# A third of the low halves moved to GpSimd, and the first tile's sums carried over by a masked product of keys and values

**Trace summary.** How to read it: one execution, slowest core, us unless ns; L and a number is a source line. 1 busy time by engine, 2 the same in 40 slices (tenths; PEclk the granted TensorE clock), 3 DMA queues, 4 the chain that set the end, 5 groups by cost and what they waited for, 6 DMA issues and landing times.

```text
span 350.5 us, 8932 instructions
## 1 busy us (share of the span) xinstructions
PE 334.9 (96%) x2441; PEld 299.0 (85%) x2441; DVE 319.0 (91%) x574; ACT 272.2 (78%) x773; POOL 208.9 (60%) x226
## 2 busy tenths in 40 slices
PE   8999868899999999999999999999998999999995
PEld 3888334799999999999999899999997788877875
DVE  5999999999999999999899899998969899988665
ACT  2997956968887888787787688879986878876751
POOL 3899102854334666766767688778877378864110
PEclk9999989999999999999999999999999999999999
DMA  5893794355444555555556654655542002220102
GB/s 163 231 286 68 228 416 138 103 148 144 121 145 137 155 157 151 163 155 155 156 158 166 175 150 137 173 167 153 135 109 77 7 16 54 61 54 30 33 30 60
DMA packets 47119, 47.02 MB, mean 134 GB/s; under 512 B 8528, under 2 KB 35312, under 8 KB 46816
## 3 DMA queue, kind: packets, MB, share of 16 engines
q1 hardware_dynamic: 42032, 37.23, 35.4%
q0 software_dynamic: 4320, 8.86, 9.9%
q10 hardware_dynamic: 720, 0.38, 0.5%
HBM read 32.88 MB, written 13.50 MB: 132 GB/s over the span
## 4 chain that ended last, share of the span: by engine, by line
PE 67%; DVE 18%; POOL 6%; issue 4%; DMA 3%; ACTq 1%; ACT 0%; SPq 0%; POOLq 0%; DVEq 0%
PE banks L571 17%; PE banks L582 17%; PE banks L708 7%; PE banks L709 7%; POOL qk_exp L516 3%; PE banks L555 2%; PE banks L790 2%; DVE x_sb L873 2%; DVE stats L287 2%; DVE qk_exp L404 2%; DVE qkv L404 1%; PE banks L375 1%; DMA qk_exp<-expert_rows,ranki 1%; PE banks L1057 1%; POOL rstd L298 1%
## 5 line engine op out<-in xcount | busy, mean ns | idle before, releaser
L499 POOL DMA_INDIRECT xg<-xn_rows,slot_tok x71 | 76.6, 1079 | 74.8 <-PE banks L555 38.7
L599 ACT ACTIVATE xT<-banks,b1T 128x128 f32<-128x128 f32 x284 | 81.7, 375 | 17.2 <-PE banks L571 16.5
L516 POOL DMA_INDIRECT qk_exp<-expert_rows,ranki x64 | 75.1, 1173 | 19.1 <-issue 18.4
L571 PE MATMUL banks<-xgT,w 128*128 128x128 f32 x568 | 75.4, 276 | 0.2 <-ACT xgT L591 0.2
L582 PE MATMUL banks<-w_sb,xT 128*128 x568 | 75.2, 275 | 0.1
L582 PEld LDWEIGHTS banks<-w_sb,xT 128*128 128x128 f32 x568 | 71.0, 191 | 0.5 <-issue 0.3
L571 PEld LDWEIGHTS banks<-xgT,w 128*128 128x128 f32 x568 | 69.0, 192 | 0.6 <-issue 0.6
L720 DVE TENSOR_TENSOR cq<-banks,phi 128x1152 f32<-128x1152 f32 x32 | 43.2, 1351 | 8.0 <-PE banks L709 7.3
L692 DVE TENSOR_TENSOR low<-outer,high 128x1152 fp32r<-128x1152 f32 x32 | 43.5, 1359 | 1.7 <-ACT high L686 1.7
L729 DVE TENSOR_REDUCE late<-cq 128x144 f32<-128x1152 f32 x32 | 43.0, 1344 | 0.1
L686 ACT CAST high<-outer 128x1152 fp32r<-128x1152 f32 x32 | 37.0, 1157 | 7.0 <-DVE outer L675 5.6
(11 more groups left out here) (216 smaller groups left out, 686.7 us busy)
## 6 DMA issues: line engine op xcount, KB each, us to landing
w<-in_L_ffn_W SPq DMA_DIRECT2D x71, 256.0 KB
expert_rows<-ye SPq DMA_DIRECT2D x71, 64.0 KB
expert_rows<-x_sb SPq DMA_DIRECT2D x2, 2048.0 KB, 10.4
x_sb<-in_L_attn_x SPq DMA_DIRECT2D x8, 256.0 KB, 4.0
xn_rows<-xn_all SPq DMA_DIRECT2D x8, 256.0 KB, 2.9
w_sb<-in_L_ffn_W SPq DMA_DIRECT2D x8, 256.0 KB, 4.0
out<-outer SPq DMA_DIRECT2D x7, 256.0 KB, 2.4
xg<-xn_rows,slot_tok POOLq DMA_INDIRECT x71
```

The source lines that it names most:

```text
L499: pool.indirect_dma_start(out=xg[n][:, :], out_offset=None, in_=xn_dram, in_offset=bass.IndirectOffsetOnAxis(ap=slot_tok[:, j:j + 1], axis ...
L516: pool.indirect_dma_start(out=y_moe[:, i, k, :], out_offset=None, in_=y_dram, in_offset=bass.IndirectOffsetOnAxis(ap=ranki[:, 0, k, i:i + ...
L571: last = nc.tensor.matmul(slot_bank(j)[:, c * P:(c + 1) * P], w1[n][:, c * P:(c + 1) * P], xgT[p][:, :], start=True, stop=True)
L599: last = nc.scalar.activation(hidT[p][:, c, :], slot_bank(j)[:, c * P:(c + 1) * P], ACT.Gelu_apprx_tanh, bias=b1T[:, ds(e * NC + c, 1)])
```

**Timings so far.**

| what | us | share of the span |
|---|---|---|
| median of 3 runs | 353.04 | |
| the profiled execution | 352.59 | |
| its span | 350.5 | 100% |
| TensorE busy (PE) | 334.9 | 96% |
| VectorE busy (DVE) | 319.0 | 91% |
| ScalarE busy (ACT) | 272.2 | 78% |
| GpSimd busy (POOL) | 208.9 | 60% |
| granted TensorE clock, mean | 0.995 | |

**Task.**

```python
# L0_attn: 16 heads of 8; q, k rotated, then elu(.) + 1
def step(carry, qkv):
    K_sum = K_sum + k_t
    KV = KV + k_t[..., :, None] * v_t[..., None, :]
    num = einsum('bhd,bhde->bhe', q_t, KV)
    den = maximum(einsum('bhd,bhd->bh', q_t, K_sum), 1e-6)
    return (K_sum, KV), num / den[..., None]
# x = x + L0_attn(xn) + L0_ffn(xn)      (L0_ffn: 8 experts, the best 2 of each token)
# xn = layernorm(x)
# x = x + L1_attn(xn) + L1_ffn(xn)      (full linear attention, gated feed-forward)
```

**Modification.** VectorE's subtraction for low stops after 768 of 1152 columns in every tile but the first; GpSimd does the last 384 (`attn_low_third`), once for each of 31 tiles, in its program order right after the gather issued in the slot of the tile before, and after that tile's running sums. TensorE's running sums no longer add the first tile's halves. Instead it multiplies the first tile's keys with its values (128 and 16 columns), VectorE masks the result by head (`attn_mask_KV`), TensorE transposes the second tile's queries, ScalarE copies them, TensorE multiplies them with the masked matrix (144 columns), and ScalarE puts the result beside the products as a ninth addend of the reduction of the second tile. Three semaphores of the layer norm become one for each layer.

```diff
@@ -175,8 +175,9 @@
     w_raw = outer[0][:, 0:8 * P].rearrange("p (n c) -> p n c", c=P)
     tri_r = sbuf("tri_r", [P, P], f32r)
     ones_r = sbuf("ones_r", [P, P], f32r)
-    cq = sbuf("cq", [P, HED])[:, :]
-    cq4 = cq.rearrange("p (e h d) -> p e h d", e=E9, d=DH)
+    DK = DH + 1
+    cq = sbuf("cq", [P, E9 * H * DK])[:, :]
+    cq4 = cq.rearrange("p (e h d) -> p e h d", e=E9, d=DK)
     phi_all = sbuf("phi", [P, 2 * 2 * 2 * D])
     phib = [phi_all[:, p * 4 * D:(p + 1) * 4 * D].rearrange("p (t c) -> p t c", t=2) for p in range(2)]
...
@@ -224,6 +225,8 @@
+    KV0 = w_in[:, 0:DA]
+    qT = w_in[:, DA:DA + P]
     bias_raw = late[:, 0:NBIAS]
     gate_row = xn_all[:, 2:4, :, :].rearrange("p n c f -> p (n c f)")
     gate_parts = gate_row.bitcast(f32r).rearrange("p (a c s e) -> p a c s e", a=NT, c=2, s=2)
...
@@ -577,6 +581,7 @@
         pe.wait_ge(gelu_ready, j + 1)
         if not from_(j, 1):
             pe.wait_ge(w2_in, 16 * NE)
+        attn_beside(pe, j, slot_bank(j))
         y = slot_bank(j)[:, 0:D]
         for c in range(NC):
             last = nc.tensor.matmul(y, hidT[p][:, c, :], w2_sb[:, ds(e * NC + c, 1), :],
...
@@ -603,6 +608,7 @@
     def out_copy(act, base, s):
         j, n = slot(base, s), s % NX
         act.wait_ge(down_ps, j + 1)
+        attn_beside_scalar(act, j, slot_bank(j))
         if from_(j, NX):
             act.wait_ge(ye_out[n], (base // NX + s // NX) * 16)
         nc.scalar.copy(ye[n][:, :], slot_bank(j)[:, 0:D]).then_inc(ye_ready, 1)
...
@@ -660,6 +666,8 @@
         if b >= 1:
             act.wait_ge(high_ready, b * 2 - 1 + r)
             act.wait_ge(low_ready, b * 2 - 1 + r)
+            if b * 2 + r > 2:
+                act.wait_ge(low_third, b * 2 - 2 + r)
         nc.scalar.copy(outer_of(r)[:, DH, :, :], phib[p][:, r, D:2 * D].rearrange("p (h d) -> p h d", d=DH)
                        ).then_inc(den_ready, 1)
...
@@ -670,6 +678,8 @@
         if from_(b, 1):
             v.wait_ge(high_ready, b * 2 - 1 + r)
             v.wait_ge(low_ready, b * 2 - 1 + r)
+            if b * 2 + r > 2:
+                v.wait_ge(low_third, b * 2 - 2 + r)
         if r == 0:
             v.wait_ge(phi_ready, b + 1)
         nc.vector.tensor_tensor(outer_of(r)[:, 0:DH, :, :],
...
@@ -682,16 +692,74 @@
         act.wait_ge(outer_ready, i + 1)
         act.wait_ge(den_ready, i + 1)
         if from_(b, 2 - r):
-            act.wait_ge(cum_ps, b * 2 - (0 if r else 2))
+            act.wait_ge(cum_ps, b * 2 - (0 if r else 3))
         nc.scalar.copy(high[kept(r, p)], outer[r]).then_inc(high_ready, 1)
     def attn_low(v, b, r, p):
         v.wait_ge(high_ready, b * 2 + r + 1)
         n = kept(r, p)
-        nc.vector.tensor_tensor(low[n], outer[r], high[n].bitcast(f32), ALU.subtract).then_inc(low_ready, 1)
+        cols = slice(0, HED if b * 2 + r == 0 else THIRD)
+        nc.vector.tensor_tensor(low[n][:, cols], outer[r][:, cols], high[n].bitcast(f32)[:, cols], ALU.subtract
+                                ).then_inc(low_ready, 1)
+
+    def attn_low_third(pool, i):
+
+
+        b, r = i // 2, i % 2
+        n = kept(r, b % 2)
+        pool.wait_ge(high_ready, i + 1)
+        if r == 1 and 1 <= b <= B - 2:
+            pool.wait_ge(phi_ready, b + 2)
+        pool.wait_ge(low_ready, i + 1)
+        pool.wait_ge(cum_ps, i)
+        nc.gpsimd.tensor_tensor(low[n][:, THIRD:HED], outer[r][:, THIRD:HED], high[n].bitcast(f32)[:, THIRD:HED],
+                                ALU.subtract).then_inc(low_third, 1)
     NBANK, EB = 3, E9 // 3
+    NEXT = 512 + H
+    first_sums = ps_all[:, EB * D:EB * D + DA]
+    THIRD = 2 * EB * D
+
+    def attn_KV(pe, b):
+
+
+        pe.wait_ge(phi_ready, b + 1)
+        k = phib[b % 2][:, 0, D:2 * D]
+        nc.tensor.matmul(first_sums[:, 0:D], k, qkv3[:, 2 * b, 2 * D:3 * D], start=True, stop=True)
+        nc.tensor.matmul(first_sums[:, D:DA], k, ones_r[:, 0:H].bitcast(f32), start=True, stop=True).then_inc(KV_ps, 1)
+
+    def attn_mask_KV(v, b):
+
+        v.wait_ge(KV_ps, b + 1)
+        nc.vector.tensor_tensor(KV0.rearrange("p (e h) -> p e h", h=H), first_sums.rearrange("p (e h) -> p e h", h=H),
+                                const("head_mask")[:, P:P + H].unsqueeze(1).broadcast_to([P, E9, H]), ALU.mult
+                                ).then_inc(KV_ready, 1)
+
+
+    QT_AT = [0] + [SUMS_AT[2 * b - 1] for b in range(1, B)]
+    REST_AT = [SUMS_AT[0] + 1] + [SUMS_AT[2 * b] for b in range(1, B)]
+
+    def attn_beside(pe, j, bank):
+
+        if j in QT_AT:
+            b = QT_AT.index(j)
+            pe.wait_ge(phi_ready, b + 1)
+            nc.tensor.transpose(bank[:, D:2 * D], phib[b % 2][:, 1, 0:D], ident)
+        if j in REST_AT:
+            b = REST_AT.index(j)
+            pe.wait_ge(KV_ready, b + 1)
+            pe.wait_ge(qT_ready, b + 1)
+            nc.tensor.matmul(bank[:, D:D + DA], qT, KV0, start=True, stop=True)
+
+    def attn_beside_scalar(act, j, bank):
+        if j in QT_AT:
+            nc.scalar.copy(qT, bank[:, D:2 * D]).then_inc(qT_ready, 1)
+        if j in REST_AT:
+            b = REST_AT.index(j)
+            if b >= 1:
+                act.wait_ge(sums_ready, 2 * b)
+            nc.scalar.copy(cq4[:, :, :, DH], bank[:, D:D + DA].rearrange("p (e h) -> p e h", h=H)).then_inc(rest_put, 1)
     def attn_cumsum(pe, b, r, p):
...
@@ -700,13 +768,20 @@
         if from_(i, 1):
             pe.wait_ge(cq_ready, i)
         pe.wait_ge(low_ready, i + 1)
-        parts = [(tri_r, kept(r, p))] + ([(ones_r, kept(0, p))] if r else [])
+        at = kept(r, p)
+        if i >= 1:
+            pe.wait_ge(KV_ready, 1 + i // 2)
+        if i == 0:
+            attn_KV(pe, 0)
+        if r == 1 and till(b, B - 2):
+            attn_KV(pe, b + 1)
         for n in range(NBANK):
             cols = slice(n * EB * D, (n + 1) * EB * D)
-            o = ps[n][:, 0:EB * D]
-            for m, (w, at) in enumerate(parts):
-                nc.tensor.matmul(o, w[:, :], high[at][:, cols], start=(m == 0), stop=False)
-                last = nc.tensor.matmul(o, w[:, :], low[at][:, cols], start=False, stop=(m == len(parts) - 1))
+            o = ps_all[:, n * NEXT:n * NEXT + EB * D]
+            if n == NBANK - 1 and i >= 1:
+                pe.wait_ge(low_third, i)
+            nc.tensor.matmul(o, tri_r[:, :], high[at][:, cols], start=True, stop=False)
+            last = nc.tensor.matmul(o, tri_r[:, :], low[at][:, cols], start=False, stop=True)
         last.then_inc(cum_ps, 1)
     def attn_apply(v, b, r, p):
...
@@ -716,17 +791,20 @@
         if from_(i, 1):
             v.wait_ge(sums_ready, i)
         q = phib[p][:, r, 0:D]
-        cum = ps_all[:, 0:NBANK * 512].rearrange("p (n c) -> p n c", n=NBANK)[:, :, 0:EB * D]
-        nc.vector.tensor_tensor(cq.rearrange("p (n e c) -> p n e c", n=NBANK, c=D),
-                                cum.rearrange("p n (e c) -> p n e c", c=D),
-                                q.unsqueeze(1).unsqueeze(1).broadcast_to([P, NBANK, EB, D]), ALU.mult
-                                ).then_inc(cq_ready, 1)
+        cum = ps_all[:, 0:NBANK * NEXT].rearrange("p (n c) -> p n c", n=NBANK)[:, :, 0:EB * D]
+        nc.vector.tensor_tensor(cq.rearrange("p (n e h d) -> p n e h d", n=NBANK, h=H, d=DK)[:, :, :, :, 0:DH],
+                                cum.rearrange("p n (e h d) -> p n e h d", h=H, d=DH),
+                                q.rearrange("p (h d) -> p h d", d=DH).unsqueeze(1).unsqueeze(1)
+                                .broadcast_to([P, NBANK, EB, H, DH]), ALU.mult).then_inc(cq_ready, 1)
     def attn_sums(v, i, r):
         v.wait_ge(cq_ready, i + 1)
         if i >= 2 and r == 0:
             v.wait_ge(y_ready, i // 2)
-        nc.vector.tensor_reduce(sums[:, r, :, :].rearrange("p h e -> p e h"), cq4, AX.X, ALU.add).then_inc(sums_ready, 1)
+        if r == 1:
+            v.wait_ge(rest_put, i // 2 + 1)
+        nc.vector.tensor_reduce(sums[:, r, :, :].rearrange("p h e -> p e h"), cq4[:, :, :, 0:DK if r else DH], AX.X, ALU.add
+                                ).then_inc(sums_ready, 1)
     def attn_reciprocal(v, b):
...
@@ -1491,6 +1569,8 @@
             for j in range(NS):
                 if j + AHEAD < NS:
                     gather(pool, j + AHEAD)
+                if j in SUMS_AT[0:NT - 1]:
+                    attn_low_third(pool, SUMS_AT.index(j) + 1)
                 for q, at in enumerate(Y_AT):
                     if j == at:
                         gathers_y(pool, q, 1)
...
@@ -1776,6 +1856,10 @@
                 attn_apply(v, b, r, p)
                 if till(b, B - 2):
                     attn_outer(v, b + 1, r, 1 - p)
+                if i == 0:
+                    attn_mask_KV(v, 0)
+                if r == 1 and till(b, B - 2):
+                    attn_mask_KV(v, b + 1)
                 attn_sums(v, i, r)
                 if r == 1:
                     attn_reciprocal(v, b)
```

(31 more changed lines are left out.)

**Estimate beforehand.** GpSimd was taken to bound the stretch with the second kind of gather: some 9 us growth there, less about 3 us won outside, gives +6 us, taken as 5. Predicted 358 us, range 348 to 366 us.

**After the run.** New time over old: 1.0247, so slower.

The changed kernel takes 361.17 us (median of 10 runs, 360.62 to 362.53), the kernel before in the same comparison 352.96 us (351.52 to 354.01): a ratio of 1.0247, 95% interval 1.0225 to 1.0269, slower by 8.2 us. The profiled execution took 362.35 us with a span of 360.6.

The account below looks back on a forecast made before the run.

Parts of the forecast that it names:

- the prediction's central step: GpSimd, beside the second kind of gather: 23 us of new work against 9 us free, so 14 us can't hide.
- How full GpSimd was: GpSimd's instructions plus 0.3 us of issue behind each gather fill 40.2 of 40 us later, 34.3 of 40 earlier.
- the length of a third: GpSimd's subtraction of 384 columns: estimated at 1.1 us, from 1.28 us for a product of 512 columns.
- The free time and the lag: GpSimd beside the second kind of gather: 9 us free, a third may lag 5 us, the stretch grows some 9 us.
- TensorE's wait for the third: In the slots' stage, a third stands in order behind the gathers and the next tile's sums wait for it.
- the gain of the tiles outside: Tiles outside the stretch with the second kind of gather, where GpSimd is free, win about 3 us.
- 0.45 us less for each sequence: VectorE's subtractions lose 0.9 us, mask and ninth addend return 0.45; about 7 us in all if TensorE and VectorE alone set the pace.
- The other side: A third takes 0.7 us or less, gathers close up, GpSimd keeps pace: about 347 us; chance of over 0.5% faster 0.25.

**Why the prediction was right.**

I predicted 358 us, with a range of 348 to 366, and slower as the likeliest side; the measured time is 361.17 us against 352.96. The direction and the main mechanism were right. Two terms of the sum were off, and two further errors offset each other.

**The main cause: GpSimd has no room for its subtractions (the thirds) where the gathers of expert rows run.** This was the prediction's central step, and the runs bear it out. The kernel before with GpSimd's third added, and without the product of keys and values, took 364.1 us; the changed kernel with everything but that third took 351.3 us. The changed kernel with the third in place and 20 of the gathers left out took 352.6 us, and the kernel before with the same gathers left out stayed at 352.8 us. So those 20 gathers cost nothing without the thirds, and with those gathers gone the thirds cost 1.3 us (352.6 against 351.3); the loss comes from both in one engine's order. Before, the gathers of the slots' rows waited 16.8 us for TensorE between 110 and 280 us, GpSimd's free time; 24 thirds of 1.07 us, 25.6 us, had to go into it, and 1.2 us of that waiting was left.

**How full GpSimd was, and the length of a third.** The prediction counted the 0.3 us of issue behind each gather as taken, which was the key to reading 60% busy as nearly full, and its estimate of 1.1 us for a third was good (1.07).

**The free time and the lag: near by luck.** The prediction gave GpSimd 9 us of free time where the gathers of expert rows run, set 23 us of thirds against it, and took 5 us off the excess of 14, since a third may lag a little before TensorE waits for it: 9 us of growth. In the trace of the kernel before, GpSimd waited 13.7 us for TensorE between 118 and 250 us, and in the changed kernel 20 thirds took 21.5 us there, an excess of 8 us and not 14. The free time was put too low and the 5 us of lag, which no run measures, came off against it. The sum of the two was right: the changed kernel lost 8.5 us between tile 8 and tile 29 and another 1.6 us after that. The loss began late, as a lag would have it: the changed kernel gained until tile 14 at 152 us, some 35 us into the stretch with these gathers.

**TensorE's wait for the third.** The prediction had TensorE's sums wait for a late third, and they do, 7.6 us in the trace. It is not the only way in which work on GpSimd costs time. In a version with the whole low half on VectorE, where GpSimd did as long a multiplication that nobody waited for, the kernel took 365.5 us, and with such a wait added 367.7 us. There VectorE was held up by about 9 us and the slots' gathered rows came late. VectorE carries more in these two versions than in the changed kernel, so they don't show how its loss would divide.

**Mis-sized: the gain of the tiles outside.** The prediction counted 3 us for the tiles where GpSimd is free, and the trace shows none. The first tile starts the new steps late: TensorE stands still for 1.5 us until 73.95 us of the span, before its first product with the masked matrix (lines of the changed kernel's timeline):

```profile
71.52 1.02 POOL L716 TENSOR_TENSOR low<-outer,high 128x384 fp32r<-128x384 f32 x1
...
71.89 1.75 DVE L685 TENSOR_TENSOR outer<-phi,qkv 128x1024 f32<-128x1024 f32 x1
...
73.56 0.29 DVE L735 TENSOR_TENSOR w_in<-banks,cst 128x144 f32<-128x144 f32 x1
...
73.95 0.48 PE L753 MATMUL banks<-w_in 128*128 128x144 f32 x2 [1.49 <-ACT xT L604]
```

The row names ScalarE, but of the two things that this product reads, ScalarE's copy of the queries had ended at 69.0 us; the other, VectorE's mask (L735), ended at 73.85 us, as it stands in VectorE's order behind outer, which a third had lengthened to 1.75 us. Tile 1 starts 1.9 us later than before. With the whole low half on VectorE it is late as well, by 2.3 us, with the mask ending just before TensorE goes on. The thirteen tiles after it win only 0.15 us each.

**Left out: VectorE is held up by GpSimd.** The prediction gave VectorE 0.45 us less for each sequence. While GpSimd subtracts, three operations of VectorE that read two SBUF tensors stretch: outer (the products of keys and values), low (its own two thirds of the subtraction) and the division of the sums. Between 110 and 280 us outer went from 1.22 to 1.33 us, low from 0.95 to 1.05 and the division from 0.43 to 0.65 us in the mean, which is 2 x 0.11 + 2 x 0.10 + 0.22, about 0.64 us for each sequence. These means come from few operations, 8 of them in that stretch, each of which met a third and grew by 0.4 to 1.5 us. So the relief was all given back. The product with the queries, which reads PSUM, took 1.351 us before and after. The Trainium skill's page GPSIMD Engine Reference, section 1 (Specifications), says that GpSimd shares its SBUF interfaces with VectorE and that instructions with two SBUF inputs contend; the trace agrees, with 1.45 us instead of 0.43 for a division that met a whole third. The change put the third behind the running sums, where VectorE's next work is the product with the queries; a GpSimd that runs late starts it over something else. In the run with half of the gathers left out the hold-up was nearly as long, 7.3 us against 7.8, at 352.6 us, so it is not the cause of the loss.

**The clock is not the cause either.** In the profiled execution the granted clock falls to 0.91 over 240 to 280 us, and after the longest wait for GpSimd, 2.4 us until 259.0 us, the stretch of 260 to 265 us has 0.50, the 1.2 GHz level. But three executions of the changed kernel with a mean clock of 1.000 took 360.6 to 360.8 us, and those at 0.980 to 0.981 took 362.2 to 362.5, so the dips add at most some 1.8 us. The kernel before with the third added took 364.1 us at a mean clock of 0.994 in its profile.

**The other side.** The way to a faster kernel was a short third and gathers that close up. Neither came. The product of keys and values, without the third, was worth 1.6 us.

What stays open: how the 14.2 us that GpSimd's multiplications for nobody add divide between its late gathers and VectorE's stretched operations. A kernel with those multiplications and half of the gathers wasn't tried.

**What to carry to other kernels.**

Before work is moved to an engine that looks idle, add up its instructions and the gaps behind them in the very stretch where the work goes, and set the sum against the pace of the stage. If it exceeds what is free, the engine becomes the limit, and others wait for the moved work or for what stands behind it in the engine's order. Where an operation of GpSimd is meant to lie beside VectorE's reads of PSUM, it has to be on time: late, it lands on reads of two SBUF tensors and takes back what it saved.

**What the runs showed of the hardware.**

- VectorE's operations on two SBUF tensors stretch while GpSimd computes on SBUF: a division of 0.43 us took 1.45 us across a subtraction of 1.00 us, so it hardly moved during it. With half of the gathers left out, 8 outers of 24 met such a subtraction near their start and took 1.70 to 2.61 us instead of 1.22. VectorE's operation was held even where it had begun first: in the changed kernel a low of 0.95 us, begun at 218.94 us while GpSimd issued a gather and 0.55 us ahead of GpSimd's subtraction, took 2.39 us. The product reading PSUM (1.35 us) and the reduction with one input (1.34 us) kept their length in all runs, also where GpSimd's subtraction lay on them.
- The hold-up goes the other way too. In the kernel before, between 60 and 285 us, the 30 gathers that GpSimd began while VectorE was inside outer or low, with over 0.15 us of it to go, took 1.59 us to issue in the mean; the 34 begun inside the product with the queries or the reduction took 0.95 us. So part of GpSimd's busy time is itself waiting: against 0.94 us, its 101 gathers between 110 and 280 us were some 17 us longer, an estimate from their means of 1.19 and 1.03 us.
- GpSimd's subtraction of 384 columns took 1.01 us in the median; the same 384 columns cost VectorE 0.41 us (1.36 less 0.95).
